# Weighting a pair of half blocks in one operation, and a head's sums in three PSUM banks, in two twelve-head graph-attention layers

### What is the reference?

```python
def _gat_layer(x, W, attn_l, attn_r, bias, src, dst, num_heads, head_dim, use_elu):
    z = (x @ W).reshape(N, num_heads, head_dim)
    el = jnp.sum(z * attn_l, axis=-1)
    er = jnp.sum(z * attn_r, axis=-1)
    e = jax.nn.leaky_relu(el[src] + er[dst], NEG_SLOPE)
    m = jax.ops.segment_max(e, dst, num_segments=N)
    ex = jnp.exp(e - m[dst])
    denom = jax.ops.segment_sum(ex, dst, num_segments=N)
    alpha = ex / denom[dst]
    out = jax.ops.segment_sum(alpha[:, :, None] * z[src], dst, num_segments=N)
    out = out + z + bias.reshape(1, num_heads, head_dim)
    return elu(out).reshape(N, num_heads * head_dim)       # both twelve-head layers
x = _gat_layer(node_features, W0, al0, ar0, b0, src, dst, 12, 64, True)
x = _gat_layer(x, W1, al1, ar1, b1, src, dst, 12, 64, True)
```

### Which lines change?

Blocks now follow each other by source: block j is source tile j // 2, destination half j % 2. `pair_weights` weighs both halves in one 1250-column operation, out of two buffers of 1250 columns in place of four of 625. The sums of a head stand in banks 0 to 2 (417, 417 and 416 columns) until the head is over; ScalarE copies them early in the next head in two operations. The halves are turned back one after the other into bank 3 (the last one of a layer into bank 0) and finished in three steps spread over two pairs, with the division and the addition into z in one operation for each 64 columns. `max_end` has three steps instead of five, since only one row has to be made for each head. The order of the maxima among the pairs is new, and head 0 has four lean pairs in place of eight lean half blocks, and waits for both halves of its rows.

```diff
-BEHIND = 4
-KEEP_AT, BACK_AT, FINISH_AT_BLOCK = 2, 3, 7
+BEHIND = 2
+KEEP_AT, BACK_AT, FINISH_AT_PAIR = 1, (2, 6), (3, 7)
+SUM_CUTS = [(0, 417), (417, 417), (834, 416)]
...
-                L.ex = [carve(at + u * HALF, P, HALF) for u in range(4)]
+                L.ex = [carve(at + u * N, P, N) for u in range(2)]
...
-        TURN_EARLY, ROWS_EARLY = 4, 4
-        TURN_FIRST, ROWS_FIRST = 6, 6
-        FIRST_MAXES = [0, 0] + [1] * 16 + [2, 2]
+        TURN_EARLY, ROWS_EARLY = 1, 1
+        TURN_FIRST, ROWS_FIRST = 7, 7
+        FIRST_MAXES = [0, 2, 2, 2, 2, 2, 2, 2, 3, 3]
+        MAXES = [2, 1, 1, 1, 2, 1, 1, 1, 0, 0]
...
+            def sum_block(h, s):
                 if s == 0 and h > 0:
+                    e.wait_ge(L.sums_sb, L.since["sums_sb"] + h)
+                e.wait_ge(L.p_ready, L.since["p_ready"] + 4 + T * h + s + 1)
+                for c, (at, w) in enumerate(SUM_CUTS):
+                    ins = e.matmul(banks[c][0:65, 0:w], L.z[:, s, h, :], weighted[:, s, at:at + w], start=(s == 0), stop=(s == T - 1))
+                ins.then_inc(L.ag_ready, 1)
...
             def turn_back(h, half):
+                kept = L.last_sums if h == L.H - 1 else L.sums
+                e.wait_ge(L.sums_sb, L.since["sums_sb"] + h + 1)
+                if half == 0 and h < L.H - 2:
+                    e.wait_ge(L.rt_sb, L.since["rt_sb"] + h + 3)
+                e.wait_ge(L.out_done, L.since["out_done"] + 2 + 2 * h + (half if h < L.H - 1 else 0))
...
             def batched_head(h, u, first, last):                     # TensorE
...
+                    if p >= BEHIND:
+                        sum_block(h, p - BEHIND)
+                    elif not first:
+                        sum_block(h - 1, T + p - BEHIND)
+                    if p in BACK_AT and not first:
+                        turn_back(h - 1, BACK_AT.index(p))
...
             def exponentials(h, j):                                  # ScalarE
+                s, half = j // 2, j % 2
+                ex = L.ex[s % 2][:, half * HALF:(half + 1) * HALF]
...
+                e.wait_ge(L.p_ready, L.since["p_ready"] + T * h + s + 3)
...
+            def keep_sums(h, last):
+                e.wait_ge(L.ag_ready, L.since["ag_ready"] + T * (h + 1))
...
+                w = SUM_CUTS[0][1]
+                e.activation(kept[:, 0:2 * w].rearrange("p (b c) -> p b c", b=2),
+                             psum[0:65, 0:2 * 512].rearrange("p (b c) -> p b c", b=2)[:, :, 0:w], ACT.Copy)
+                e.activation(kept[:, 2 * w:N], banks[2][0:65, 0:N - 2 * w], ACT.Copy).then_inc(L.sums_sb, 1)
...
+            def pair_weights(h, s):                                  # VectorE
+                if not (isinstance(h, int) and h == 0):
+                    e.wait_ge(L.ag_ready, L.since["ag_ready"] + T * (h - 1) + s + 1)
+                e.wait_ge(L.e_ready, L.since["e_ready"] + 2 + 2 * T * h + 2 * s + 2)
+                e.scalar_tensor_tensor(out=weighted[:, s, :], in0=L.ex[s % 2], scalar=2.0, in1=AT[:, s, :],
+                                       op0=ALU.min, op1=ALU.mult).then_inc(L.p_ready, 1)
...
+            def finish_step(h, half, step):
...
+                for d in range(HT):
+                    zh = L.z[:, half * HT + d, h, 0:64]
+                    ins = e.scalar_tensor_tensor(out=zh, in0=sums[:, d, 0:64], scalar=rd[:, d:d + 1], in1=zh, op0=ALU.mult, op1=ALU.add)
...
+            def batched_head(h, u, i, more):
+                at = 0
+                for p in range(T):
+                    for half, begin in enumerate(FINISH_AT_PAIR):
+                        if p == begin + 1:
+                            finish_step(h - 1, half, 1)
+                    if more and p == T - 1:
+                        max_end_step(h + 2, u, 1)
+                    pair_weights(h, p)
+                    for half, begin in enumerate(FINISH_AT_PAIR):
+                        if p == begin:
+                            finish_step(h - 1, half, 0)
+                        if p == begin + 1:
+                            finish_step(h - 1, half, 2)
+                    for n in range(MAXES[p] if more else 0):
+                        max_tile(h + 2, u, i + 1, at)
+                        at += 1
+                    if more and p >= T - 2:
+                        max_end_step(h + 2, u, 0 if p == T - 2 else 2)
```

More of the change, by code:

```diff
@@ L417, in graph_transformer @@
                 at += 2 * N
-                L.ex = [carve(at + u * HALF, P, HALF) for u in range(4)]
+                L.ex = [carve(at + u * N, P, N) for u in range(2)]
                 L.elt = carve(at, 24, N)
                 at += 4 * HALF
[L422 to L425, removed]
+                L.row = [carve(Z_AT + T * 12 * 65, P, N), carve(at, P, N)]
+                at += N
+                L.sums = carve(Z_AT + T * 12 * 65, 65, N)
+                L.last_sums = carve(P_AT + CK * C, 65, N)
             else:
@@ L436, in graph_transformer @@
                 at += HALF
[L437 to L440, removed]
+                if L.spill:
+                    L.og = [carve(OG_AT + u * L.D, P, L.D) for u in range(2)]
                 L.rt = [carve(at + u * P, 2 * T, P) for u in range(2)]
@@ L1096, in block_exponents, with back_bank @@
             return psum[0:P, mid - CUT:mid - CUT + HALF]
-        def sums_in(half):
-            return (banks[2 * half][0:65, 0:CUT], 0, CUT), (banks[2 * half + 1][0:65, 0:HALF - CUT], CUT, HALF)
+        def back_bank(L, h, half):
+            return banks[0 if isinstance(h, int) and h == L.H - 1 and half else TURN_BANK]
         def gat_tensor(e, L):
@@ L1307, in join_row @@
             def join_row(h, j):
-                half, u = j // T, h % 2
-                if j == (FIRST_BLOCK if h == 0 else 0):
+                half, u = j % 2, h % 2
+                if j == (LEAN if h == 0 else 0):
                     e.wait_ge(L.r2_in[u], L.since["r2_in"][u] + 16 * (h // 2 + 1))
@@ L1317, in join_row @@
                 ins.then_inc(L.joined, 1)
-            def sum_block(h, half, s):
+            def sum_block(h, s):
                 if s == 0 and h > 0:
[L1322 to L1329, removed]
-            def turn_back(h, half):
-                kept = L.last_sums[half] if h == L.H - 1 else L.sums
-                e.wait_ge(L.sums_sb, L.since["sums_sb"] + 2 * h + half + 1)
+                    e.wait_ge(L.sums_sb, L.since["sums_sb"] + h)
[3 more added lines that the diff above has]
+                ins.then_inc(L.ag_ready, 1)
+            def turn_back(h, half):
+                kept = L.last_sums if h == L.H - 1 else L.sums
[3 more added lines that the diff above has]
+                e.wait_ge(L.out_done, L.since["out_done"] + 2 + 2 * h + (half if h < L.H - 1 else 0))
                 for d in range(HT):
-                    ins = e.transpose(banks[2 * half][0:P, d * 65:(d + 1) * 65], kept[:, d * P:(d + 1) * P], ident[0:65, 0:65])
+                    at = (half * HT + d) * P
+                    ins = e.transpose(back_bank(L, h, half)[0:P, d * 65:(d + 1) * 65], kept[:, at:at + P], ident[0:65, 0:65])
                 ins.then_inc(L.back, 1)
@@ L1343, in batched_head @@
                             join_row(h, j)
[L1344 to L1352, removed]
+                    if p >= BEHIND:
[4 more added lines that the diff above has]
+                        turn_back(h - 1, BACK_AT.index(p))
                     if p == (TURN_FIRST if first else TURN_EARLY) and not last:
+                        if h >= 2:
+                            e.wait_ge(L.out_done, L.since["out_done"] + 2 + 2 * (h - 1))
                         turn_r(h + 1, 1 - u)
             spread_r(0)
-            if not L.batched:
-                spread_r(1)
             if L.batched:
                 turn_r(0, 0)
+            spread_r(1)
+            if L.batched:
                 open_blocks()
@@ L1364, in gat_tensor @@
                 for s in range(T - BEHIND, T):
-                    sum_block(L.H - 1, 1, s)
-                turn_back(L.H - 1, 1)
+                    sum_block(L.H - 1, s)
+                for half in range(2):
+                    turn_back(L.H - 1, half)
                 return
@@ L1616, in rows @@
                         e.wait_ge(L.parted, L.since["parted"] + h - 1)
-                    e.activation(L.rt[u][0:T, :], banks[TURN_BANK][0:T, 0:P], ACT.Copy).then_inc(L.rt_sb, 1)
+                    e.activation(L.rt[u][0:T, :], banks[TURN_BANK][0:T, 0:P], ACT.Copy,
+                                 scale=1.0 if isinstance(h, int) and h == 0 else -1.0).then_inc(L.rt_sb, 1)
                     return
@@ L1629, in relu @@
             def relu(h, u, i, j):
-                half, s = j // T, j % T
+                s, half = j // 2, j % 2
                 if lean_block(h, j):
                     return
-                if j == (FIRST_BLOCK if isinstance(h, int) and h == 0 else 0):
+                if j == (LEAN if isinstance(h, int) and h == 0 else 0):
                     e.wait_ge(L.er_in[u], L.since["er_in"][u] + 16 * (i + 1))
```

(64 more changed lines are left out.)

122 lines of the change are left out of this document (46 added, 76 removed).

### Where does the old version spend its time?

One profiled execution on the slowest core, in us unless ns is written; L12 is line 12 of the kernel. 1 busy time (PEld: TensorE's weight loads), 2 busy tenths in 40 slices (PEclk: granted clock), 3 DMA queues, 4 the chain that ended last, 5 costly groups with the idle time before them and its releaser, 6 DMA issues.

```text
span 3009.3 us, 37685 instructions
## 1 busy us (share of the span) xinstructions
PE 2675.1 (89%) x11493; PEld 1723.8 (57%) x11494; DVE 1815.8 (60%) x3601; ACT 1127.8 (37%) x1897; POOL 230.0 (8%) x316
## 2 busy tenths in 40 slices
PE   6996899998689999889888699889999899896996
PEld 4664454555344555556566444478888555565775
DVE  7888999975899997475421244585652333733111
ACT  1212899992289999221033211121121111201111
POOL 0000100000011000000011300000000000001332
PEclk9997999999799999999889899899999999997998
DMA  3000011010001100101246521122213110124655
GB/s 101 21 16 36 34 43 43 34 42 14 35 34 39 45 35 17 39 18 51 104 155 233 165 74 58 47 74 90 84 47 126 53 46 14 39 93 153 171 121 140
DMA packets 74727, 209.73 MB, mean 70 GB/s; under 512 B 11321, under 2 KB 24067, under 8 KB 72107
## 3 DMA queue, kind: packets, MB, share of 16 engines
q1 hardware_dynamic: 51709, 139.72, 12.9%
q0 software_dynamic: 15200, 49.29, 6.4%
q10 hardware_dynamic: 7700, 19.20, 1.8%
HBM read 156.43 MB, written 54.49 MB: 70 GB/s over the span
## 4 chain that ended last, share of the span: by engine, by line
PE 41%; DMA 6%; DVE 5%; issue 2%; ACT 1%; POOL 0%; ACTq 0%; SPq 0%; DVEq 0%; POOLq 0%
PE psum L1287 16%; PE psum L1121 11%; PE psum L1445 4%; PE psum L1454 4%; PE psum L1254 2%; DMA arena<-xn_rows,arena 2%; DVE arena L1917 1%; DMA xn_rows<-arena 1%; PE psum L1414 1%; DVE arena L2063 1%; PE psum L1380 1%; DMA arena<-raw 1%; DMA arena<-y_rows,arena 1%; PE psum L1110 0%; DMA out_x<-arena 0%
## 5 line engine op out<-in xcount | busy, mean ns | idle before, releaser
L1121 PE MATMUL psum<-arena 128*125 128x384 f32 (+1 forms) x1776 | 641.8, 519 | 4.4 <-ACT arena L1535 4.2
L1327 PE MATMUL psum<-arena 125*65 125x313 f32 (+1 forms) x1920 | 560.3, 434 | 28.5 <-DVE arena L2076 28.4
L1287 PE MATMUL psum<-arena 125*125 125x256 f32 (+3 forms) x2040 | 511.6, 412 | 4.9 <-DVE arena L2126 4.3
L1121 PEld LDWEIGHTS psum<-arena 128*125 128x125 f32 x1776 | 331.8, 190 | 283.5 <-issue 113.8
L1287 PEld LDWEIGHTS psum<-arena 125*125 125x125 f32 x2040 | 382.0, 188 | 124.3 <-DVE arena L2126 4.5
L2076 DVE SCALAR_TENSOR_TENSOR arena<-arena,edge_counts 125x625 f32<-125x625 f32 x480 | 373.5, 814 | 42.4 <-ACT arena L1654 42.2
L1327 PEld LDWEIGHTS psum<-arena 125*65 125x65 f32 x1920 | 263.4, 139 | 230.3 <-DVE arena L2076 46.8
L1654 ACT ACTIVATE arena<-psum,el 125x625 f32<-125x625 f32 x464 | 342.3, 780 | 89.8 <-DVE arena L2076 49.6
L2007 DVE CUSTOM_DVE_ANT_0 arena<-arena,no_edge_bias 125x1250 bf16<-125x1250 f32 x250 | 364.4, 1458 | 3.3 <-DMA arena<-el_rows 0.2
L1641 ACT ACTIVATE psum<-arena,el 125x625 f32<-125x625 f32 x464 | 345.1, 782 | 0.0
L1315 PE MATMUL psum<-row_parts,row_ones 128*125 128x313 bf16 (+1 forms) x928 | 213.9, 315 | 48.6 <-DMA row_parts<-r_parts 22.7
(11 more groups left out here) (244 smaller groups left out, 2581.4 us busy)
## 6 DMA issues: line engine op xcount, KB each, us to landing
arena<-el_rows SPq DMA_DIRECT2D x49, 610.4 KB
arena<-in_L_ffn_W SPq DMA_DIRECT2D x16, 1152.0 KB, 8.9
arena<-in_L_w SPq DMA_DIRECT2D x16, 768.0 KB, 6.3
raw<-arena POOLq DMA_DIRECT2D x38, 250.0 KB, 3.0
y_rows<-arena SPq DMA_DIRECT2D x23, 384.0 KB, 2.6
arena<-raw SPq DMA_DIRECT2D x8, 1000.0 KB
arena<-in_x SPq DMA_DIRECT2D x20, 375.0 KB
xn_rows<-arena ACTq DMA_DIRECT2D x20, 375.0 KB
```

What stands on the lines that cost most here:

```text
L1121: ins = e.matmul(bank[0:P, 0:w], L.xt[u][:, k, :], L.w_sb[:, k, at:at + w], start=(k == 0), stop=(k == L.KT - 1))
L1287: ins = e.matmul(banks[2 + 2 * (j % 2) + c][0:P, 0:w], Ph[half][:, s, d * P:(d + 1) * P], (L.zh[u] if L.spill else L.z)[:, s, at:at + w], ...
L1327: ins = e.matmul(o, L.z[:, s, h, :], Ph[half][:, s, at:to], start=(s == 0), stop=(s == T - 1))
```

### How long did it take before?

| | |
|---|---|
| Time, median of 3 runs | 3014.05 us (3009.75 to 3015.22) |
| Profiled execution | 3010.98 us, span 3009.3 us |
| PE busy | 2675.1 us (89%) |
| DVE busy | 1815.8 us (60%) |
| ACT busy | 1127.8 us (37%) |
| POOL busy | 230.0 us (8%) |
| L2076, weighting (DVE) | 373.5 us in 480 operations |
| L2007, maxima (DVE) | 364.4 us in 250 operations |
| L1641 and L1654, Relu and exponential (ACT) | 345.1 and 342.3 us in 464 each |
| L1327, sums (PE) | 560.3 us in 1920 instructions |

### What happened to the run time?

Run time went up by 1.4%.

The changed kernel took 3054.89 us (3052.73 to 3058.53), the kernel before 3012.53 us on the same chip: a ratio of 1.0137, with a 95% interval of 1.0121 to 1.0152. It is 42 us slower, where 2991 us was forecast. The profiled spans differ by 44.6 us (3053.9 against 3009.3).

What follows compares the result with a forecast made beforehand. VectorE was taken to pace heads 1 to 9, with ScalarE almost even after the change. A 27 us gain there, head 0 balanced, less 4 us of tail, gave net 23 us: 2991 us, range 2977 to 3006.

Steps and rivals of the forecast that it cites:

- the gain in the middle heads: Heads 1 to 9 of both twelve-head layers: 31.0 us a head, 1.5 us saved each, 27 us in all.
- VectorE was to need 30.8 us a head: Middle heads: VectorE's work falls by 1.7 us from 32.48 us; 0.2 us of waits allowed, so 31.0 us a head.
- the sum's three savings: VectorE's work in a middle head: joint weighting 0.5 us, finish 0.7 us, end of maxima 0.5 us; together 1.7 us.
- weighting both halves at once: VectorE, ten pairs a head: one 1250-column operation takes 1.39 us instead of 1.44 for two, saving 0.5 us a head.
- The finish: VectorE finishing a head's sums: two halves at 1.2 us each instead of 2.19 and about 0.9, saving 0.7 us.
- The end of the maxima: VectorE, each head: five dependent small steps become three that stand apart, saving 0.5 us.
- ScalarE's floor: 30.22 us a head from the last two heads before, plus a 0.25 us copy, less a few tenths for fewer copies.
- The longer start: Head 0 of each layer waits for the second half of its two rows, giving back about 1 us a layer.
- a shorter first head: Head 0 of each layer: VectorE's work gains about 1 us, balanced by the wait for its rows.
- the tail: End of each layer: both halves' sums copied, turned and finished after the last block, about 2 us a layer, 4 us in all.
- strongest way to slower: ScalarE waits over 1.5 us a head through copied sums and full pair buffers: about 3022 us; slower overall had chance 0.06.

### Why was the prediction wrong?

The forecast was 2991 us, 23 us faster; the kernel got 42 us slower, outside the range. Of the 65 us between the two, 19 to 25 us are stalls of ScalarE that the forecast didn't have, 27 us are the gain in the middle heads that didn't come, and most of the rest is the start of each layer with its first two heads, its last two heads and its tail.

**The main cause was in no term of the sum: ScalarE's instruction fetch at the jump back of a loop.** ScalarE runs heads 2 to 9 of each twelve-head layer as a loop over two heads. In the changed kernel's first layer, after each of three jumps back, it issued no instruction for 5.1 to 5.2 us (0.2 us in the kernel before), then four, and then none for another 1.8 to 2.1 us, though it had passed its waits for data. Everything else came to a stop behind it, and 3 us into the 5.6 us in which TensorE stood idle its granted clock fell to 0.50 of full speed, the lower of its two levels, 1.2 GHz, for 6.8 us: six matmuls that take 2.27 us took 3.69. Heads 3 to 8 took 215.1 us instead of 194.8. With 16 satisfied waits put ahead of this loop, and nothing else changed, they took 195.75 us and the kernel 3034.44 us: 20 us less by the medians, 25 us less when each is set against the kernel before on its own chip. With 48 such waits ahead of the second layer's loop in the kernel before, the same stall, 5.6 us three times, appeared there. So it is the place of the loop in ScalarE's program that makes it, and the change only moved the loop: counted in the compiled program, its body begins at number 317 and not at 324, and is 294 instructions long and not 287. The records in the traces agree: in both kernels 607 of ScalarE's stand ahead of the first jump back, and 294 and 287 lie between one jump and the next.

The Trainium skill, page "Runtime: NRT & Kernel Launch", section "Instruction fetch mechanics", says that instructions are fetched in blocks of 256, that the engine holds two blocks, and that a taken branch to a target outside of them has to wait for a fetch. The traces agree: with a bound between numbers 317 and 324, the changed kernel's first loop stands in three blocks and stalls (5.2 us), the three other loops of the two kernels stand in two and don't, and the two loops behind added waits came out as this bound would have it. The second pause fits too, as it came after four instructions, at number 321. That the stall is a fetch is inferred from this; the traces hold no record of the fetch itself.

**What the stall costs depends on who has work left.** In the kernel before with 48 waits added, 16.8 us of stalls made the layer only 9.3 us longer: VectorE was behind and worked on, weighing, finishing and finding the maxima, until 1026 us of a stall that began at 1020. In the changed kernel the three stalls with their second pauses are 21 us, and heads 3 to 8 were 19.4 us longer than without them. There is no maximum after pairs 8 and 9, so VectorE was up to date at the jump and waited 4.64 us of one stall.

**VectorE was to need 30.8 us a head instead of 32.48, and a head to take 31.0.** It is right that VectorE sets the pace of a middle head, but it needs 32.60 us. Of the sum's three savings one held: weighting both halves at once saved 0.46 us a head, forecast 0.5. The finish was to save 0.7 us and saved 0.25: five 64-column operations take 0.19 us each, 0.96 us, and with the two short ones a half holds VectorE 1.45 us, not 1.2. The end of the maxima saved 0.26 us of the 0.5, since its steps still wait for each other's results. And a term was missing: the ten maxima held VectorE 1.09 us a head more, though they are the same ten operations. The trace shows where. Each waits for VectorE's last counted result, and so does a reciprocal or another maximum behind it, but a weighting doesn't. In the kernel before a weighting follows every maximum, 1.38 us after its start; in the new order two maxima of a head stand ahead of another maximum (1.60 us) and two ahead of a reciprocal (1.57 to 1.70 us), together 0.9 us. The other 0.2 us are in the six ahead of a weighting, two of which run beside GpSimd's operations and take 1.54 us themselves and not 1.45. Two weightings a head do too, 1.67 us and not 1.46, so the weighting's own saving would be larger without this. GpSimd's four operations of a head took 5.89 us where they took 3.09; why the operations of both engines are longer beside each other now, and VectorE's maximum was not before, no run isolates. One maximum after each pair gave nothing back (3034.94 us against 3034.44): it ended the waits of maxima for each other, but put slowed maxima beside GpSimd's work.

**The forecast took 30.2 us as ScalarE's floor, from the last two heads of the kernel before.** That row belonged to the old order. In the new one the same two heads took 31.50 us (31.22 in the second layer), and with one maximum less for VectorE the middle heads stopped at 31.8 us, with 1.85 us a head of ScalarE's waits for TensorE (0.5 before). TensorE may not begin a head's sums before ScalarE has copied 1250 columns, 0.7 us of waiting a head, and its turns back stand ahead of the joined rows that ScalarE needs:

```profile
1062.79 0.66 PE L1340 MATMUL psum<-ident,arena 65*125 65x65 f32 x5
...
1063.29 0.70 PE L1318 MATMUL psum<-row_parts,row_ones 128*125 128x313 bf16 x4
...
1063.96 1.46 ACT L1657 ACTIVATE arena<-psum,el 125x625 f32<-125x625 f32 x2 [0.53 <-PE psum L1318]
```

At the 31.8 us of that run a head would have gained 0.7 us, not 1.5, even with all of VectorE's saving.

**The longer start was to be balanced by a shorter first head, and the tail was to cost 4 us.** The tail grew by 3.2 and 2.7 us, a little over the 2 us a layer that were forecast. The first exponential of a layer came 3.2 and 5.7 us later after the first copy of its rows (3.2 and 4.0 us with the 16 waits), and head 0 gave none of it back: it was itself 6.4 and 1.9 us longer, of which head 1 returned 2.9 and 3.3. These parts, with 1.5 us for the last two heads of the first layer and 1.1 us for those of the second, and 1 us a layer in the middle heads, add up to some 20 us in the traces of the kernel with the 16 waits; measured it was 3034.44 against 3016.76 us on the same chip, 17.7 us. This is read from the traces; the one run that shortened the start, by 1.3 and 1.2 us, moved the total by less than it could be measured.

The forecast named as its strongest way to slower that ScalarE waits 1.5 us a head for the copied sums and full pair buffers, so that nothing is left but start and tail. That the gain was lost, and that a longer start and tail were left, came true; not the way to it. In four middle heads ScalarE waited 10.8 us for VectorE and TensorE (with the 16 waits, so without stalls) where it had waited 10.3 us in the kernel before. It was VectorE's own operations that took the gain; had they not, the waits between the engines would have left 0.7 of the 1.5 us a head. Neither of these is the largest part of the 42 us: that is the stalls.

### What carries over to other kernels?

Where an engine runs a loop of some hundred instructions, look at its first instruction after each jump back, before and after an edit: a gap of some 5 us at equal distances that no data explains can be the place of the loop, and a few harmless instructions ahead of it are the test and the mend. Count what an operation saves up to the start of the next one, with the wait for its own result, and not by its duration; and take the floor of the second engine from the new order's chain of waits, since rows of the old order don't hold once what it waits for has moved.

### What did the runs show of the hardware that was not expected?

A jump back costs 0.2 us or 5.1 to 5.7 us, by nothing but the number of instructions that stand ahead of the loop (16 took it away, 48 brought it on). Where the body began four instructions short of the inferred bound of blocks, a second pause of 1.8 to 2.1 us followed. A view that infers releasers can hide such a stall: in the kernel before with 48 waits added it put 4.89 us of it down to VectorE, whose weighting had just ended when ScalarE came back:

```profile
1025.96 1.46 ACT L1654 ACTIVATE arena<-psum,el 125x625 f32<-125x625 f32 x2 [4.89 <-DVE arena L2080]
```

The sequencer's records of this stall (start us, duration us, operation) show that ScalarE did not come to its wait for data (EVENT_SEMAPHORE) until then:

```
1019.937 0.045 COMPARE_BRANCH
1020.287 0.783 ACTIVATE
1025.653 0.059 FUSED_REGOPS
1025.752 0.035 ALU_OP
1025.826 0.017 EVENT_SEMAPHORE
```

The ACTIVATE there is the second half of the Relu, issued ahead of the jump.

VectorE's 1250-column operations were longer beside GpSimd's four short ones: a weighting took 1.67 us and not 1.46, a maximum 1.54 us and not 1.45, and GpSimd's four took 5.89 us a head where they had taken 3.09.
